# Reordering the last stream of a graph network kernel: later second products, earlier factors, rests in the node stream

### What is the reference?

```python
    # attention layer, behind the projections
    ee = jnp.exp(e - emax[dst])
    denom = jax.ops.segment_sum(ee, dst, num_segments=N)
    alpha = ee / denom[dst]
    msg = h[src] * alpha[:, :, None]
    agg = jax.ops.segment_sum(msg, dst, num_segments=N)
    out = agg.reshape(N, HEADS * HEAD_DIM) + xn @ W_res + bias
    out = layer_norm(out, ln2_g, ln2_b)
    ff = gelu_tanh(out @ ffn_w1 + ffn_b1) @ ffn_w2 + ffn_b2
    return out + ff
...
    # experts
    w = jax.nn.softmax(feat @ Wr + br, axis=-1)
    h = jnp.einsum('bfd,edh->bfeh', x, W1) + b1
    h = jax.nn.relu(_bn(h, g1, be1, m1, v1))
    h = jnp.einsum('bfeh,ehk->bfek', h, W2) + b2
    h = jax.nn.relu(_bn(h, g2, be2, m2, v2))
    y = jnp.einsum('bfeh,ehd->bfed', h, Wo) + bo
    return jnp.einsum('bfed,fe->bfd', y, w)
```

### What was edited?

It edits the two generators of steps, and nothing that an engine does in a step. In the edge stream, `factors` of step i + 1 come ahead of the tile's place and the sums when the iteration makes no tile. In the node stream `output` follows `hidden` at a distance of two steps, where it was one. There are three `rest` steps, of cost 0.7, 1.2 and 1.0, and one `pause` is cut from 1.4 to 0.7. Neither has work on any engine; a `pause` also makes some waiting followers due, and a `rest` does not.

```diff
@@ edge_stream
         late = waiting[:1]
+        if not late and i + 1 < NJ:
+            put(("factors", i + 1), 0.6)
         for t in late:
             put(("tile", t), 1.3)
             if t + 1 < NT:
...
         for t in late:
             put(("add", t), 0.6)
-        if i + 1 < NJ:
+        if late and i + 1 < NJ:
             put(("factors", i + 1), 0.6)
         if i < NJ:
             put(("low", i), 1.2)
@@ node_stream
     yield ("turn_rows", h), 1.8, (("rows_lo", h),)
-    yield ("pause", g), 1.4, ()
-    for z in range(8 * nh + 1):
+    yield ("rest", g), 0.7, ()
+    yield ("pause", g), 0.7, ()
+    for z in range(8 * nh + 2):
         hh, m = divmod(z, 8)
         if z < 8 * nh:
             yield ("hidden", h + hh, m), 0.8, (("ht_lo", h + hh, m),)
-        if z:
-            yield ("output", h + (z - 1) // 8, (z - 1) % 8), 0.8, ((("taken", h + hh - 1),) if m == 0 else ())
+        if z >= 2:
+            yield ("output", h + (z - 2) // 8, (z - 2) % 8), 0.8, ((("taken", h + hh - 1),) if m == 1 else ())
...
+    yield ("rest", g), 1.2, ()
     yield ("mom2_a", g), 0.8, ()
     yield ("mom2_b", g), 2.0, ()
     yield ("mom2_c", g), 0.5, ()
...
         if s == 4:
+            yield ("rest", g), 1.0, ()
             yield ("pause", g), 1.2, ()
         yield ("prepare", g, s), cost, late.get(s, ())
```

### What did one profiled run look like?

One profiled execution on the slowest core, in us unless ns is written; L12 is line 12 of the kernel. 1 busy time (PEld: TensorE's weight loads), 2 busy tenths in 40 slices (PEclk: granted clock), 3 DMA queues, 4 the chain that ended last, 5 costly groups with the idle time before them and its releaser, 6 DMA issues.

```text
span 3187.2 us, 51685 instructions
## 1 busy us (share of the span) xinstructions
PE 2734.2 (86%) x17241; PEld 2437.9 (76%) x17241; DVE 2191.2 (69%) x5199; ACT 1531.5 (48%) x2928; POOL 1744.4 (55%) x1691
## 2 busy tenths in 40 slices
PE   8468888888898866846799899998999989999998
PEld 7357877777687656746789788887988879788887
DVE  9635555556465565657777878788787887977754
ACT  6112333333233333423456666665666656666665
POOL 0477777777777715547655555455555555644100
PEclk9989999999899886866789999999999999999999
DMA  3666666666666611677787777677786777867534
GB/s 101 184 185 200 187 194 193 182 195 198 186 201 189 190 52 38 216 193 218 236 249 221 249 210 241 222 224 237 212 258 203 240 230 222 255 204 222 160 119 139
DMA packets 369271, 625.87 MB, mean 196 GB/s; under 512 B 86045, under 2 KB 237599, under 8 KB 368995
## 3 DMA queue, kind: packets, MB, share of 16 engines
q1 hardware_dynamic: 290659, 407.24, 40.4%
q0 software_dynamic: 75168, 211.78, 23.4%
q10 hardware_dynamic: 3168, 3.42, 0.3%
HBM read 508.86 MB, written 113.37 MB: 195 GB/s over the span
## 4 chain that ended last, share of the span: by engine, by line
PE 34%; DVE 13%; issue 5%; ACT 4%; POOL 3%; DMA 2%; SPq 1%; DVEq 0%; ACTq 0%
PE PB L117 26%; POOL G L2095 3%; DVE WGl L2443 2%; PE PB L2124 2%; PE PB L2126 2%; DVE G L2437 1%; PE PB L2139 1%; DVE XR L2616 1%; DVE H1l L2604 1%; DMA RI<-resd 1%; ACT WGh L2290 1%; ACT TFm L2363 1%; DVE YtM L122 1%; PE PB L2187 1%; DVE AR L2482 1%
## 5 line engine op out<-in xcount | busy, mean ns | idle before, releaser
L2095 POOL DMA_INDIRECT G<-tab,SRCL x784 | 877.1, 1119 | 725.5 <-DVE WGl L2443 511.6
L900 POOL DMA_INDIRECT G<-tab,SRCL x782 | 768.5, 983 | 261.8 <-issue 246.5
L2363 ACT ACTIVATE TFm<-PB,BIA,SCL 128x512 f32<-128x512 f32 (+1 forms) x416 | 312.4, 751 | 250.4 <-PE PB L117 236.7
L932 PE MATMUL PB<-G,OR 128*128 128x257 f32 x782 | 265.9, 424 | 110.5 <-DMA G<-tab,SRCL 90.8
L2290 ACT CAST WGh<-G 128x1056 fp32r<-128x1056 f32 x196 | 210.4, 1074 | 271.7 <-DVE G L2437 259.3
L117 PE MATMUL PB<-H1h,MW 128*128 128x512 f32 (+1 forms) x832 | 299.4, 401 | 25.6 <-DVE H1l L2604 16.7
L117 PE MATMUL PB<-MW,H2h 128*128 128x256 f32 x1568 | 294.7, 286 | 18.6 <-DVE H2l L2604 18.0
L117 PE MATMUL PB<-YTMh,MW 128*128 128x512 f32 (+1 forms) x832 | 292.6, 401 | 1.2 <-ACT TF L2328 0.8
L117 PEld LDWEIGHTS PB<-MW,H2h 128*128 128x128 f32 x1568 | 244.0, 191 | 26.3 <-DVE H2l L2604 19.7
L2124 PE MATMUL PB<-WGh,OR 128*128 128x264 f32 x784 | 221.4, 309 | 49.3 <-DVE WGl L2443 39.6
L2443 DVE TENSOR_TENSOR WGl<-G,WGh 128x1056 fp32r<-128x1056 f32 x196 | 245.7, 1254 | 14.9 <-ACT WGh L2290 14.2
(11 more groups left out here) (348 smaller groups left out, 7775.8 us busy)
## 6 DMA issues: line engine op xcount, KB each, us to landing
MW<-msplit SPq DMA_DIRECT2D x312, 512.0 KB
ord<-OR SPq DMA_DIRECT2D x392, 128.0 KB
OR<-ord SPq DMA_DIRECT2D x196, 256.0 KB, 4.2
ROW<-relrow SPq DMA_DIRECT2D x196, 128.0 KB
G<-tab,SRCL POOLq DMA_INDIRECT x1566
msplit<-FWs SPq DMA_DIRECT2D x68, 256.0 KB
tab<-ACC SPq DMA_DIRECT2D x7, 896.0 KB, 7.4
resd<-RSG SPq DMA_DIRECT2D x49, 128.0 KB, 2.2
```

The costliest lines, as they stand in the source:

```text
L900: po.indirect_dma_start(b.G[:, u % RU, q, 0:256], None, c.tab0, bass.IndirectOffsetOnAxis(ap=c.SRCL[:, 2 * u + q:2 * u + q + 1].bitcast(U3 ...
L932: pe.matmul(PB[w % 2][:, 0:257], b.OR[:, u % RH, 0, :], b.G[:, u % RU, 0, :], start=first, stop=False)
L2095: po.indirect_dma_start(b.G[:, j % RP, u, :], None, c.tab1, bass.IndirectOffsetOnAxis(ap=c.SRCL[:, 4 * j + u:4 * j + u + 1].bitcast(U32), ...
L2363: a.activation(b.TM[:, m, 0:n], PB[of][:, 0:n], ACT.Relu, bias=b.BIA[:, l, q:q + 1], scale=b.SCL[:, l, q:q + 1]).then_inc(relu, 1)
```

### How long did it take before?

| what | value |
|---|---|
| time, median of 3 runs | 3191.93 us (3189.16 to 3193.68) |
| the profiled execution | 3188.88 us |
| its span | 3187.2 us |
| TensorE busy (PE) | 2734.2 us, 86% |
| VectorE busy (DVE) | 2191.2 us, 69% |
| ScalarE busy (ACT) | 1531.5 us, 48% |
| GpSimd busy (POOL) | 1744.4 us, 55% |
| mean granted TensorE clock | 0.924 |

### Did it help?

Change in run time: -0.46%.

| what | before | after |
|---|---|---|
| time, median of 16 runs each | 3193.10 us (3187.53 to 3198.32) | 3178.79 us (3167.98 to 3190.56) |
| ratio to before | | 0.9954, 95% interval 0.9941 to 0.9966 |
| the profiled execution, its span | 3188.88 us, 3187.2 us | 3172.0 us, 3170.4 us |

The kernel became 0.46% faster, 14 us. The two profiled executions differ by 17 us, so a few of those are the choice of execution.

A forecast was written before the change was run, and what follows sets the result against it. The prediction took TensorE to set the pace from about 1700 to 2900 us. From 3191.9 us it took 12 (factors), 5 (distance) and 6 (rests) and added 12 (held-up sums, returning waits): 3181 us, range 3162 to 3203 us.

The forecast's parts named there:

- the rests: VectorE's stands for the finished FFN bank (24.4 us) and the exponentials (22.7 us): other work ahead saves 6 us.
- the factors: Tile products' waits for E, 11.0 us steady and 10.0 us in the start: factors running ahead save 12 us.
- TensorE sets the pace: From about 1700 to 2900 us: TensorE is busy 1125.8 of 1200 us; only its standing still can be shortened.
- sums held up and waits that return: Whole change: moved factors need VectorE's same-step factor before sums, and vanished waits partly return; 12 us charged.
- the strongest way to the other side: Steady stretch: late VectorE factors hold up about 147 moved steps, giving 3207 us; chance of over 0.2% slower 0.18.
- The distance of two: FFN's second products in the start: two steps of distance remove 5 of 5.3 us waiting for HT9l.
- VectorE's wait for HT9h stays: VectorE's largest wait, 65.7 us, stays: the low part keeps its place in the plan, only its reader moves.

### Why was the prediction right, and where its terms were not?

The kernel was forecast at 3181 us and measured at 3178.8 us. The number was right, but by terms that missed in both directions: the rests gave far more than their term, and the factors cost where they were to gain. That the misses cancelled to within 3 us is luck.

**What bounds the stretch.** The forecast said that TensorE sets the pace from 1700 to 2900 us and that only its standing still can be shortened. This holds. The same 144 edge steps (from about 1720 us on) take 13.0 us less, TensorE's busy time in them is nearly equal (1161.6 and 1163.1 us), and its idle time fell from 75.8 to 61.3 us.

**The main cause: the rests.** The forecast gave them 6 us. The three rests alone made the kernel 1.05% faster, 3157.9 us against 3194.4 us, so this is the term that was mis-sized: it measured some 33 us (1.05% of 3193 us). Before, VectorE stood 24.4 us for the last second products of a group's FFN and 22.7 us for the router's exponentials. The read of the FFN bank was next in its queue, right behind the low part that the last products need. Ahead of the exponentials it had other work, but too little. At one such place its last item ahead of them started at 2324.92 us and took 0.55 us, and ScalarE came to the exponentials only then:

```profile
2325.57 1.28 ACT L2352 ACT_TABLE_LOAD   x1
2326.86 0.23 ACT L2352 ACTIVATE LG<-LG 128x32 f32<-128x32 f32 x1
```

```profile
2327.12 0.19 DVE L2574 TENSOR_REDUCE LM<-LG 128x4 f32<-128x32 f32 x1 [1.66 <-ACT LG L2352]
```

With a rest ahead of each, work of the other streams fills the place, and with the three rests alone the first wait is gone and the second is 3.6 us. That the rests bring the gain is shown. That it comes from the two waits together is supported and not shown: the rest ahead of the moments alone removed its wait and made the kernel 0.42% slower, the rest ahead of the share alone took part of both waits and made it 0.38% faster (0.22 to 0.53%), and the two together removed both but for 1.7 us and made it 0.77% faster (0.48 to 1.06%), so the last two intervals just touch. In the traces of these last two the idle time differs by only 3.6 us (59.3 and 55.7 us), and the time at 1.2 GHz by 23.9 us (30.7 and 6.8 us). A rest also shifts all that follows: 2.2 units of it at the start of the node stream took VectorE's wait for the FFN bank down to 1.5 us and still made the kernel 3.0% slower. How much of the gain is such a shift of the merge stays open. Why the first rest alone loses, whether by the longer waits for the experts' input (15.7 us against 7.9 us) or by the 54.6 us at the lower clock (27.3 us before), was not taken apart.

What the forecast had too small in that term can be seen. It took about a sixth of TensorE's waits for VectorE's low parts and for the routers' shares W (35.4 us) as what VectorE's stalls cost. With the rests alone these waits fell by 7.4 us, close to the 6 us, of which W is 5.5 us; the low parts H2l, H1l and YTMl still cost 28.0 us against 29.9 us. The rest of the gain came at tiles that the term did not count: DEN (the softmax denominators) fell from 9.9 to 2.1 us, E (the edges' factors) at the tile from 11.0 to 5.1 us, and XR (the result rows), 2.8 us, went to nothing. By this reading, a stall of an engine that walks its list in order delays everything behind it, and the price is not found in a few of those waits alone.

**The earlier factors: wrong sign.** The forecast gave them 12 us of gain at the tile products, and charged 12 us to the whole change for sums held up and waits that return. Alone they changed nothing (3195.0 us against 3194.4 us), and on top of the rests they took back two thirds of the gain (3180.5 us with both against 3190.0 us before on that chip, 0.33% faster, where the rests alone gave 1.05%). The step that failed is that TensorE would wait less for E, VectorE's product of the gathered factors. It now waits for E in two places. TensorE comes to the factors of step i + 1 sooner and needs VectorE's E of step i there, so it stands there ahead of the sums (13.5 us for E in the steady stretch, where it had no such wait), and the tile's own wait rose from 11.0 to 16.3 us. By the plan the sums come later on TensorE against VectorE's queue, and so does the evacuated window: VectorE waited 50.2 us for it where it waited 11.7 us, and only 8.5 us with the rests and the distance but without the moved factors. VectorE's wait for the factors, 29.9 us, fell to 8.4 us, so one stop was exchanged for another. This was named as the strongest way to the other side, a late factor holding up the sums; it happened. The price given there was 15 us, with nothing won elsewhere. Alone the factors cost nothing, beside the rests some 23 us (0.9967 against 0.9895) and beside rests and distance some 16 us (0.9954 against 0.9904).

**The distance of two: the wait went, the time didn't.** The 5.3 us of TensorE waiting for HT9l in the start went with the whole change, as said. With the distance alone the kernel took 3195.2 us against 3194.4 us, so the term measured nothing. The start is from the first to the 49th low part of the edges, and that took 319.5 us before and 319.1 us after the whole change. TensorE waited elsewhere there. With the distance alone, from 1440 to 1700 us, its wait for HT9l fell to 1.0 us, but that for E at the tile rose from 10.0 to 19.4 us; in the kernel after, the factors wait 15.9 us for E in that time. That VectorE's wait for HT9h stays was right: 65.7 us before and 81.0 us after.

**The clock's share.** A stop of TensorE can cost more than its length. The kernel after has this place on TensorE:

```profile
2204.38 0.72 PE L2144 MATMUL PB<-NDW,OT 128*128 128x16 f32 x4 [2.03 <-DVE E L2433]
2204.95 0.78 PE L117 MATMUL PB<-YTMh,MW 128*128 128x512 f32 x1
2205.53 0.63 PE L117 MATMUL PB<-YTMl,MW 128*128 128x512 f32 x1
2205.95 1.05 PE L117 MATMUL PB<-YTMh,MW 128*128 128x512 f32 x2
2206.81 0.63 PE L117 MATMUL PB<-YTMl,MW 128*128 128x512 f32 x1
```

After 2.03 us of waiting for E, products of 512 columns start every 0.43 us (5.53 to 5.95 and 6.81 to 7.23), where at other places they start every 0.23 us (2302.73, 2302.96 and 2303.20 us in the kernel before). The granted clock is 0.50 from 2205 to 2208 us and 1.00 from 2200 to 2204 us, ahead of the end of the wait. That is the lower of two levels, 1.2 and 2.4 GHz. The page "TensorE: Matmul & The Clock Gate" of the Trainium skill, section "Part 1: The HAM clock gate", gives the same two levels and says that activity releases the lower one. Not every stop costs this: the distance alone had 77.5 us of idle time over the 144 edge steps and 17.1 us at 1.2 GHz, the whole change 61.3 and 34.1 us. Rests and factors together ran 54.6 us of the 144 edge steps at 1.2 GHz, the rests alone 27.3 us. An estimate from that is (54.6 - 27.3) / 2 = 14 us, at half the clock, of the 23.6 us between them (1230.0 less 1206.4 us); 7.2 us are more idle time. A single trace of each carries this, and the clock differs from run to run: of the recorded runs of the kernel after, those with a mean granted clock of 0.929 to 0.932 took 3168 to 3170 us, and those with 0.920 to 0.922 took 3188 to 3191 us.

The wait for the exponentials has a part of fixed length behind it. For each group ScalarE loads a table ahead of the exponential, and the load took 1283 ns in all nine cases of the steady stretch, before and after. The page "ScalarE: Activation LUTs" of the Trainium skill, section "What ACT_TABLE_LOAD costs", gives the same figure for the load, so the trace agrees there. It adds a drain of about 1380 ns, which doesn't show here: in the lines above, the load ends at 2326.85 us and the exponential starts at 2326.86 us, and ScalarE's cast ahead of the load ended at 2325.55 us. The change removes no load; with the rest VectorE has other work meanwhile.

### What carries over to other kernels?

Where several streams are merged into one order for in-order engines, look for the places where an engine's next item needs the result of its own last one, or of one shortly before, by way of another engine, and try to put work of another stream there. Measure it, as the same order change can cost elsewhere; judge it by the idle time of the bounding engine over a fixed piece of work. To move a producer earlier can only pay if its own inputs are there earlier too. Measure the parts of such a change one by one and in pairs: here one part held more than twice the gain of the whole, another took half or more of it back, and two rests whose separate effects (0.42% slower, 0.38% faster) add up to nothing gave 0.77% together.

### What did the runs show that was not expected?

The merge is far more sensitive than its costs suggest: 2.2 units of rest per group at the start of the node stream made the kernel 3.0% slower, and the same 2.2 units ahead of two results 0.77% faster. In the slow one TensorE spent 174.1 of 1325.0 us at 1.2 GHz, though it was busy 91% of that stretch. The spread from run to run differs between orders too: 3176.0 to 3214.5 us with the factors alone and 3191.8 to 3206.3 us with the distance alone, 12 runs each on the same chip. It doesn't follow the factors alone, as the rest ahead of the share, without them, had 3165.7 to 3193.6 us (12 runs).
